# The start of a linear-attention and expert kernel: kv of chunk 0 on VectorE, prefix sums 0 and 1 ahead of projections 2 and 3

### Which function is being tuned?

```python
q = elu(x @ Wq.T) + 1; k = elu(x @ Wk.T) + 1; v = x @ Wv.T      # 16 heads of 8
kv_cumsum = cumsum(einsum('blhd,blhe->blhde', k, v), axis=1)
k_cumsum  = cumsum(k, axis=1)
out = einsum('blhd,blhde->blhe', q, kv_cumsum) / einsum('blhd,blhd->blh', q, k_cumsum)
x = layernorm(x + out.reshape(b, l, 128) @ Wo.T)
# then: router, top 2 of 8 experts, gelu(gate0) * gate1, linear, combine, layernorm
```

### What was edited?

The constants are loaded in two transfers, with x of chunk 1 ahead of both. VectorE makes kv of chunk 0 in three parts, GpSimd no longer does. TensorE's, ScalarE's and VectorE's orders in the first seven steps are rewritten. The diff, cut to its core:

```diff
-for _name, _n in (("tri", P), ("stri", P), ("ident", P), ("ones", P), ("centre", D + E), ("block", H * HE), ...
+for _name, _n in (("tri", P), ("ident", P), ("block", H * HE), ("centre", D + E), ("stri", P), ("ones", P), ...
+FIRST = CONST["block"][1]
...
             load(0, 0, 1)
-            sp.dma_start(C[:, :], consts).then_inc(c_loaded, 16)
-            for j in range(1, GROUP):
-                load(j, j, j + 1)
+            load(1, 1, 2)
+            sp.dma_start(C[:, 0:FIRST], consts[:, 0:FIRST]).then_inc(c_loaded, 16)
+            load(2, 2, 3)
+            sp.dma_start(C[:, FIRST:], consts[:, FIRST:]).then_inc(c2_loaded, 16)
             sp.dma_start(w_rs[:, :], rscale).then_inc(rs_loaded, 16)
+            load(3, 3, 4)
...  GpSimd
-            for m in range(-2, 2):
+            for m in range(-1, 2):
                 step(0, m, None)
...  TensorE, prefix
-                pe.wait_ge(kv_done, n + 1)
+                if n:
+                    pe.wait_ge(kv_done, n + 1)
                 for b, (h0, h1) in enumerate(HEADS):
+                    if n == 0 and b < 2:
+                        pe.wait_ge(kv0_done, b + 1)
+                    elif n == 0:
+                        pe.wait_ge(kv_done, 1)
...  TensorE, step
-                if isinstance(g, int) and g == 0 and m < 2:
-                    if m < 0:
-                        project(g, m + 3)
-                        if m < -1:
-                            keep_warm(4)
-                        else:
-                            clear_state()
-                    if m == 0:
-                        prefix(0, 0)
-                        project(g, m + 3)
-                        fold_router()
-                    if m == 1:
-                        state(0, 0)
-                        inter(0, 0)
-                        project(g, m + 3)
-                        fold_output()
+                if g == 0 and m < 4:
+                    if m == -3:
+                        project(0, 0)
+                        keep_warm(3)
+                    if m == -2:
+                        project(0, 1)
+                        clear_state()
+                        keep_warm(3)
+                    if m == -1:
+                        prefix(0, 0)
+                        state(0, 0)
+                        inter(0, 0)
+                        project(0, 2)
+                    if m == 0:
+                        prefix(0, 1)
+                        fold_router()
+                        project(0, 3)
+                    if m == 1:
+                        state(0, 1)
+                        inter(0, 1)
+                        fold_output()
+                        project(0, 4)
+                    if m == 2:
+                        pe.wait_ge(fold_used, 2)
+                        turn_o(0, 0)
+                        put_out(0, 0)
+                        prefix(0, 2)
+                        project(0, 5)
+                    if m == 3:
+                        turn_o(0, 1)
+                        state(0, 2)
+                        inter(0, 2)
+                        put_out(0, 1)
+                        project(0, 6)
                     return
...  ScalarE, step
+                if g == 0 and m < 4:
+                    if m < -1:
+                        inputs(0, m + 3)
+                    if m == -1:
+                        copy_qT(0, 0)
+                        inputs(0, 2)
+                    if m == 0:
+                        scale_router()
+                        copy_qT(0, 1)
+                        cast_constants()
+                        inputs(0, 3)
+                    if m == 1:
+                        keep_router()
+                        keep_output()
+                        inputs(0, 4)
+                    if m == 2:
+                        copy_oT(0, 0)
+                        copy_y(0, 0)
+                        copy_qT(0, 2)
+                        inputs(0, 5)
+                    if m == 3:
+                        copy_oT(0, 1)
+                        copy_y(0, 1)
+                        inputs(0, 6)
+                    return
...  VectorE
+            def outer_first():
+
+                ve.wait_ge(phi_done, 1)
+                ve.wait_ge(act_in, 3)
+                for b, (h0, h1) in enumerate(HEADS):
+                    a = v1[:, 0, h0 * HE:h1 * HE].rearrange("p (h e) -> p h e", e=HE)
+                    k = qk[:, 0, D + h0 * HD:D + h1 * HD].rearrange("p (h d) -> p h d", d=HD)
+                    by = [P, h1 - h0, HE, HD]
+                    ve.tensor_tensor(kv[:, 0, h0 * HE * HD:h1 * HE * HD].rearrange("p (h e d) -> p h e d", e=HE, d=HD),
+                                     a.unsqueeze(3).to_broadcast(by), k.unsqueeze(2).to_broadcast(by),
+                                     ALU.mult).then_inc(kv0_done if b < 2 else kv_done, 1)
...  VectorE, attend
-                if exists(g, m + 3) and n:
+                if n == 2:
+                    features(0, 4)
+                if exists(g, m + 3) and n > 3:
                     features(g, m + 3)
...  behind the three products
+                if n == 1 or n == 3:
+                    features(0, 3 * (n + 1) // 2)
...  behind the reduction
                 if n == 0:
-                    features(g, m + 3)
+                    features(0, 2)
+                if n == 2:
+                    features(0, 5)
...  VectorE, step
-                    if exists(g, m + 2):
-                        features(g, m + 2)
-                    if isinstance(g, int) and g == 0 and m == -2:
+                    if g == 0 and -2 <= m < 0:
+                        features(0, m + 2)
+                    if g == 0 and m == -2:
+                        outer_first()
+                    if g == 0 and m == -1:
                         set_up_routing()
```

More of the change, by code:

```diff
@@ L53 @@
 _at = 0
-for _name, _n in (("tri", P), ("stri", P), ("ident", P), ("ones", P), ("centre", D + E), ("block", H * HE), ("desc", GROUP * E),
+for _name, _n in (("tri", P), ("ident", P), ("block", H * HE), ("centre", D + E), ("stri", P), ("ones", P), ("desc", GROUP * E),
                   ("tok", CHUNKS * K), ("ebase", E), ("tile", MOST), ("row", MOST), ("euler", GROUP), ("half", 2 * GROUP), ("pad", PADS)):
@@ L202, in build @@
         c_loaded = sem("c_loaded")
+        c2_loaded = sem("c2_loaded")
+        kv0_done = sem("kv0_done")
         wr_loaded = sem("wr_loaded")
@@ L427, in _ @@
             pool.memset(pads[:, :, :], 0.0).then_inc(pool_set_up, 1)
-            pool.wait_ge(c_loaded, 16)
+            pool.wait_ge(c2_loaded, 16)
             pool.wait_ge(pool_set_up, 2)
@@ L572, in fold_router @@
             def fold_router():
-                pe.wait_ge(c_loaded, 16)
+                pe.wait_ge(c2_loaded, 16)
                 pe.wait_ge(w_r_done, 1)
@@ L644, in step @@
                         prefix(g, m - 1)
-                if isinstance(g, int) and g == 0 and m == 2:
-                    pe.wait_ge(fold_used, 2)
                 if exists(g, m - 2):
@@ L807, in cast_constants @@
             def cast_constants():
-                ac.wait_ge(c_loaded, 16)
+                ac.wait_ge(c2_loaded, 16)
                 ac.copy(stri_b[:, :], const("stri")).then_inc(set_up, 1)
@@ L817, in step @@
                     ac.preload_act_table_set("gelu_apprx_tanh_and_others")
-                if isinstance(g, int) and g == 0 and m == 0:
-                    copy_qT(0, 0)
+                if g == 0 and m < 4:
[23 more added lines that the diff above has]
+                    return
                 if exists(g, m + 3):
                     inputs(g, m + 3)
-                if isinstance(g, int) and g == 0 and m == -3:
-                    cast_constants()
-                if isinstance(g, int) and g == 0 and m == -2:
[L825 to L830, removed]
+                if exists(g, m - 1):
                     copy_qT(g, m - 1)
@@ L894, in set_up_routing @@
             def set_up_routing():
-                ve.wait_ge(c_loaded, 16)
+                ve.wait_ge(c2_loaded, 16)
                 ve.tensor_copy(rows[:, :, :, D + 1].bitcast(I32),
```

### What did one profiled run look like?

One profiled execution on the slowest core, in us unless ns is written; L12 is line 12 of the kernel. 1 busy time (PEld: TensorE's weight loads), 2 busy tenths in 40 slices (PEclk: granted clock), 3 DMA queues, 4 the chain that ended last, 5 costly groups with the idle time before them and its releaser, 6 DMA issues.

```text
span 183.5 us, 3375 instructions
## 1 busy us (share of the span) xinstructions
PE 158.4 (86%) x799; PEld 110.0 (60%) x799; DVE 124.4 (68%) x445; ACT 81.1 (44%) x294; POOL 121.7 (66%) x109
## 2 busy tenths in 40 slices
PE   7998999978997989479668999999999999889920
PEld 5765765644554656446544776677766777569610
DVE  0279999999999999999987674444344443402960
ACT  2444444445443532127226555565555655400560
POOL 7696555554889998880776777777778756640850
PEclk9999999999999699999999999999999999999996
DMA  4798000000010000011610544554433211117751
GB/s 121 189 416 352 0 5 2 0 0 0 15 33 16 29 29 31 31 44 42 152 44 29 119 123 134 167 132 117 116 98 105 76 40 36 43 43 256 233 162 38
DMA packets 16658, 16.59 MB, mean 90 GB/s; under 512 B 2704, under 2 KB 14480, under 8 KB 16512
## 3 DMA queue, kind: packets, MB, share of 16 engines
q1 hardware_dynamic: 13248, 10.64, 19.8%
q0 software_dynamic: 2304, 4.69, 7.6%
q10 hardware_dynamic: 1088, 1.05, 1.7%
HBM read 9.64 MB, written 6.73 MB: 89 GB/s over the span
## 4 chain that ended last, share of the span: by engine, by line
PE 41%; DVE 32%; issue 11%; DMA 5%; POOL 4%; ACT 2%; DVEq 1%; POOLq 0%; ACTq 0%; SPq 0%
PE bank L684 18%; DVE prod L937 11%; PE bank L696 10%; DVE num L944 7%; PE bank L704 5%; POOL zbuf L461 3%; DMA pl<-both 3%; PE bank L676 2%; DVE bank L955 2%; DVE qk L909 2%; PE bank L526 2%; DVE state_m L922 2%; DVE rden L961 2%; PE bank L610 2%; PE bank L732 1%
## 5 line engine op out<-in xcount | busy, mean ns | idle before, releaser
L497 POOL DMA_INDIRECT both<-yout,zin x39 | 37.3, 957 | 15.3 <-DVE yout L1177 8.9
L442 POOL TENSOR_TENSOR kv<-v,qk 128x1152 f32<-128x1152 f32 x16 | 34.9, 2180 | 16.3 <-DVE qk L909 16.2
L684 PE MATMUL bank<-w_g,zinT 128*128 x78 | 40.0, 595 | 0.6 <-ACT zinT L850 0.6
L461 POOL DMA_INDIRECT zbuf<-rows,slot x32 | 31.5, 983 | 13.6 <-issue 7.8
L696 PEld LDWEIGHTS bank<-w_l,actT 128*128 128x128 f32 x156 | 23.1, 190 | 19.7 <-issue 17.0
L541 PE MATMUL bank<-kv,C 128*128 128x432 f32 (+1 forms) x96 | 34.9, 501 | 0.0
L1177 DVE COPY yout<-bank 128x128 f32<-128x128 f32 x39 | 11.3, 291 | 33.1 <-PE bank L696 33.0
L541 PEld LDWEIGHTS bank<-kv,C 128*128 128x128 f32 x96 | 17.7, 198 | 13.4 <-issue 13.2
L696 PE MATMUL bank<-w_l,actT 128*128 x156 | 24.0, 276 | 1.1 <-ACT actT L860 1.1
L937 DVE TENSOR_TENSOR prod<-bank,qk 128x432 f32<-128x432 f32 (+1 forms) x48 | 23.7, 548 | 0.0
L855 ACT ACTIVATE gelu<-bank 128x256 f32<-128x256 f32 x39 | 15.0, 385 | 16.8 <-PE bank L684 16.8
(11 more groups left out here) (123 smaller groups left out, 259.6 us busy)
## 6 DMA issues: line engine op xcount, KB each, us to landing
zin<-zbuf SPq DMA_DIRECT2D x39, 65.0 KB, 2.0
w_g<-in_gate_w SPq DMA_DIRECT2D x4, 512.0 KB, 8.0
w_l<-in_lin_w SPq DMA_DIRECT2D x1, 1024.0 KB, 10.6
pl<-both SPq DMA_DIRECT2D x4, 256.0 KB, 4.9
pl<-both ACTq DMA_DIRECT2D x4, 256.0 KB, 5.5
out<-pl SPq DMA_DIRECT2D x8, 128.0 KB, 1.8
both<-yout,zin POOLq DMA_INDIRECT x39, 2.3
zbuf<-pads SPq DMA_DIRECT2D x8, 65.0 KB
```

The costliest lines, as they stand in the source:

```text
L442: pool.tensor_tensor(kv[:, s, :].rearrange("p (h e d) -> p h e d", e=HE, d=HD), a, b, ALU.mult).then_inc(kv_done, 1)
L461: pool.indirect_dma_start(zbuf, bass.IndirectOffsetOnAxis(ap=slot[:, g, r, j:j + 1].bitcast(U32), axis=0), rows[:, GROUP * g + j, r, :], N ...
L497: pool.indirect_dma_start(both, bass.IndirectOffsetOnAxis(ap=zin[:, b, D + 1:D + 2].bitcast(U32), axis=0), yout[:, b, :], None).then_inc(p ...
L684: pe.matmul(gate_ps[b % 2][:, :], zinT[:, b % 2, :], w, start=True, stop=True).then_inc(gate_done, 1)
```

### What were the times without the change?

| | |
|---|---|
| median of 3 runs | 186.98 us (186.84 to 187.38) |
| the profiled execution's own time | 185.34 us |
| its span | 183.5 us |
| busy, TensorE / VectorE / ScalarE / GpSimd | 158.4 / 124.4 / 81.1 / 121.7 us |
| granted TensorE clock, mean | 0.983 |
| chain that ended last | PE 41%, DVE 32%, issue 11%, DMA 5%, POOL 4% |

### What happened to the run time?

The kernel now needs 0.51% more time.

The changed kernel takes 187.52 us (185.94 to 188.55, 20 runs) against 186.81 us before (185.44 to 187.46, 20 runs). The ratio is 1.0051, with a 95% interval of 1.0026 to 1.0076: slower by 0.95 us, somewhere between 0.5 and 1.4. (The two medians are 0.71 us apart; the ratio is formed over all runs, and what follows goes by it.)

A forecast was written before the change was run, and what follows sets the result against it. The prediction took the chain of waits up to about 75 us to run almost wholly through VectorE; 187.0 us plus 1.4 for later fifth products gave 188.4 us. Likeliest was 188.3 us, range 185.6 to 190.4.

The forecast's parts named there:

- The early start wins about 3 us: VectorE's first products start near 9.1 us instead of 11.60, second near 13.9 instead of 17.25: about 3 us of lead.
- Prefix 0 is held only by TensorE's own work in front of it: Chunk 0's prefix on TensorE: VectorE makes the first third of kv by about 7 us; prefix held until about 8.2.
- Three waits for ScalarE, and a fourth, enter TensorE's path: TensorE waits: output fold about 0.7 us, output of chunk 0 0.9, projection 7 1.0, output of chunk 1 0.3.
- The third products are still ahead, the fourth behind: VectorE's third products end at 21.4 us, still 1.8 ahead; the fourth at 28.5, against 27.5 before.
- Fifth products 1.4 us later, at 31.8: After the fourth products VectorE owes features of 6 and 7, reduction and tail, 3.4 us; fifth at 31.8, 1.4 later.
- The shift reaches the end in full: From VectorE's fifth products through the scatters to the expert tiles: no slack, so their shift reaches the end in full.
- 188.4 us in sum: Whole kernel: 187.0 us plus the fifth products' 1.4 us delay gives 188.4 us; chance of slower 0.62.
- The path to "faster": TensorE's waits overlap VectorE's work, only VectorE sets the pace, 1.8 us of lead stays: 185.2 us; chance of faster 0.22.

### Why the forecast of slower held, and what it mis-sized

The main cause of the measured 0.5% is the new order of TensorE's first steps. It sets steps that wait for ScalarE ahead of prefix sums 2 and 3, and VectorE then stands idle for their banks, 0.79 us ahead of the third products and 2.36 us ahead of the fourth, which eats a lead of 3.7 us. Two turned steps show it: with prefix 3 ahead of projection 7 the ratio to the kernel before went from 1.0051 to 0.9974 (0.9939 to 1.0008), and with prefix 2 ahead of the output of chunk 0 too it went to 0.9918 (0.9874 to 0.9962), with VectorE's work unchanged. The start accounts for 0.46 us of the 0.95; where the rest comes from is not shown.

- *The early start wins about 3 us.* Forecast: first products near 9.1 us, second near 13.9. Measured: 8.93 and 13.57, a lead of 2.7 and 3.7 us. Right, a little short.
- *Prefix 0 is held only by TensorE's own work in front of it.* Measured: it began at 7.89 us without a wait. Right. And most of the lead comes from the order, not from the new place of kv: with kv and loads changed but the old orders the first products started at 10.91 us (11.60 before, 8.93 with the whole change), and the fifth at 30.00; with the new orders but kv on GpSimd the first started at 9.69.
- *Three waits for ScalarE, and a fourth, enter TensorE's path: 0.7, 0.9, 1.0 and 0.3 us.* The trace has 0.58 ahead of the output fold, 0.97 ahead of the output of chunk 0, 1.01 ahead of projection 7 and 0.47 ahead of the output of chunk 1: 3.03 us for a forecast of 2.9. Right, and it is the step that decides the sign.
- *The third products are still ahead, the fourth behind.* Forecast: 1.8 us ahead at the end of the third, 1.0 behind at the end of the fourth. Measured: 20.71 for 23.12, 2.4 ahead; 27.75 for 27.49, 0.26 behind.
- *Fifth products 1.4 us later, at 31.8.* Measured: 30.85, 0.46 us later. This is the term that was mis-sized. The largest part is projection 3, which the forecast let end at 14.8 us; it ended at 14.15, as prefix 0 began at 7.89 instead of 8.2 and what follows it overlaps more than was reckoned. A small part of that was open to chance: six of the filler matmuls ahead of prefix 0 took 1.20 us here, and the same six 1.29, 1.51 and 1.56 in the other kernels with this start, whose prefix 0 began at 7.91 to 8.07. From projection 3 to the end of prefix 3 the forecast took 13.3 us, and the trace has 13.07. From the end of the fourth products to the fifth it took 3.4, and the trace has 3.10.
- *The shift reaches the end in full.* Up to the expert tiles it does: the 0.46 us are still 0.45 at the seventh products (41.27 for 40.81) and 0.48 at the first tile (97.69 for 97.21). There the version with prefix 3 turned is 0.52 us ahead of the kernel before and the one with both turned 1.70, and their ratios give 0.5 and 1.5 us. From the first tile to the last, the profile of the changed kernel loses 1.4 us more, on which the forecast had no word. A stretch of about 3 us at a granted clock of 0.50 lies on its first tiles, as in the profiles with kv back on GpSimd and with the old orders: from the first tile to the last these three took 61.6 us. Where the stretch lay ahead of the tiles (both turned versions) or was absent (the kernel before), it was 59.9 to 60.2.
- *188.4 us in sum.* Measured 187.52 beside 186.81. The difference by ratio, 0.95 us, is twice the 0.46 of the start, and the low end of its interval (0.5) just meets it. So a second cause is neither needed nor excluded. It could be that the stretch of low clock falls on the expert tiles more often; it is not peculiar to the new orders, since it lay there with the old orders too (0.50 from 97 to 100 us, in an execution of 186.41 us), and how often it does in either kernel is not on record. That a forecast of 1.4 came as near to 0.95 as it did is in part luck: its own mechanism was worth 0.46.

The path to "faster" that the forecast named, 185.2 us if the waits hid behind VectorE's work, is what the last turned version shows in part: with the waits ahead of prefix 2 and 3 out of the way its ratio of 0.9918 is 1.5 us below the kernel before.

VectorE's own order holds a small part of the 0.46 us. The features of chunk 6 stand behind the fourth products, though VectorE was idle for 2.36 us ahead of them and ScalarE had their inputs ready at 23.98 us. Made there, as in the kernel before, they would bring the fifth products some 0.2 us forward; this is an estimate from these rows and was not run.

### What carries over to other kernels?

A lead at the head of a pipeline is kept only if the engine that feeds the pacing engine keeps it too: follow the new order step by step on the feeder, adding for each step what it waits for, until the pipeline runs in its steady order again. Put work that the pacing engine waits for (here the prefix sums) ahead of work that reuses a buffer just filled (two projections in a row through one bank cost 1.01 us) or that waits for a copy queued behind other copies. Work moved onto the pacing engine is free where that engine was idle: behind 1.49 us of kv on VectorE the features of the next chunk started at 7.80 us, and at 7.82 with kv on GpSimd. And where single executions scatter by more than the change is worth, compare moments ahead of the scatter: here the first expert tile came 0.48 us later, while the spans of the two profiles differed by 2.4.

### What did the runs show of the hardware?

VectorE's join of two SBUF tiles (exp and relu to the features) ended behind GpSimd's kv wherever that was already running. It takes 0.41 to 0.43 us alone. With GpSimd busy it lasted 1.28 us before (10.18 to 11.46, GpSimd's kv until 11.17), 1.07 with kv of chunk 0 on GpSimd (7.82 to 8.89, kv until 8.61) and 1.08 in the version with kv on VectorE and the old orders (9.69 to 10.77, kv until 10.49): each time it ends 0.28 to 0.29 us behind GpSimd. The three products, which read one operand from PSUM, took 1.47 us beside a running kv. The Trainium skill, in "SBUF — State Buffer", section "Who interferes with whom", says that a VectorE instruction with two SBUF inputs contends with a GpSimd instruction that reads SBUF; these rows agree. The new order had none of these stretched joins, and that is part of the lead of the second products: before, the join of chunk 4 stretched to 1.35 us just ahead of them (15.97 to 17.32).

VectorE made kv of chunk 0, 1152 columns in three operations, in 1.49 us (6.37 to 7.86), and GpSimd needs 2.16 to 2.20 us for the same in one.
